# Graph stages written out instead of looped, with the early count builds three blocks later

### What does this kernel compute?

```python
xn = _layernorm(x)
agg = jax.ops.segment_sum(xn[src], dst, num_segments=N)       # N = 3125, 256 columns
h = jax.nn.relu(agg @ W_rel + b_rel + xn @ W_root)            # 512 columns
i, f, g, o = jnp.split(h @ W_ih.T + b_ih + b_hh, 4, axis=-1)
h_lstm = sigmoid(o) * jnp.tanh(sigmoid(i) * jnp.tanh(g))
x = x + h_lstm @ W_fc + b_fc + mix(xn)
x = x + experts(layernorm(x))                                 # routed, top 2 of 8
```

### What does the change do?

The loop over pairs of stages becomes a loop of the program that writes the kernel, so that all stages stand one after the other as straight code, with constants in place of register values, on every engine. On TensorE the six early builds stand ahead of aggregation blocks 5, 8, 11, 14, 17 and 20 instead of 2, 5, 8, 11, 14 and 17.

```diff
@@ def each_stage(eng, body):
     body(Stage(0, 0, 0, TPG, TPG, False))
-    with eng.Fori(0, (FULL_GROUPS - 2) // 2) as i:
+    for i in range((FULL_GROUPS - 2) // 2):
         body(Stage(2 * i + 1, i, 1, TPG, TPG, True))
         body(Stage(2 * i + 2, i + 1, 0, TPG, TPG, True))
     g = FULL_GROUPS - 1
@@ TensorE, stage(s)
                 early = rounds(s.build_tiles, range(EARLY))
                 for it in range(SRC_BLOCKS):
-                    if it % 3 == 2 and it // 3 < len(early):
-                        build(s.g + 1, 1 - s.parity, it // 3)
+                    if it % 3 == 2 and 0 < it // 3 <= len(early):
+                        build(s.g + 1, 1 - s.parity, it // 3 - 1)
```

### What did one profiled run look like?

How to read it: one execution, slowest core, us unless ns; L and a number is a source line. 1 busy time by engine, 2 the same in 40 slices (tenths; PEclk the granted TensorE clock), 3 DMA queues, 4 the chain that set the end, 5 groups by cost and what they waited for, 6 DMA issues and landing times. The chain is left out here.

```text
span 1200.1 us, 26049 instructions
## 1 busy us (share of the span) xinstructions
PE 1038.8 (87%) x8618; PEld 995.7 (83%) x8619; DVE 689.1 (57%) x1803; ACT 525.8 (44%) x1259; POOL 294.5 (25%) x337
## 2 busy tenths in 40 slices
PE   1635899999999999999899999981899999999997
PEld 1425789998988999898899989980899999999997
DVE  6997556656575665657566563223455455555554
ACT  4522243342524434253433424112566666666664
POOL 6100000102021020202101020111255556456633
PEclk9956899999999999999999999655799999999999
DMA  7421000101010110101011010104827663645712
GB/s 245 126 99 58 2 6 22 38 8 45 1 44 10 36 44 2 45 1 44 10 37 36 10 36 1 27 16 138 229 36 186 176 173 55 169 96 130 188 33 36
DMA packets 66315, 80.81 MB, mean 67 GB/s; under 512 B 9334, under 2 KB 57824, under 8 KB 66108
## 3 DMA queue, kind: packets, MB, share of 16 engines
q1 hardware_dynamic: 40924, 48.87, 13.5%
q0 software_dynamic: 25312, 30.80, 11.7%
HBM read 58.16 MB, written 22.37 MB: 67 GB/s over the span
## 5 line engine op out<-in xcount | busy, mean ns | idle before, releaser
L210 PE MATMUL bank<-hTh,w_ihh 128*128 128x250 f32 (+1 forms) x624 | 193.9, 311 | 4.6 <-DVE hTl L1547 4.6
L212 PE MATMUL bank<-hTh,w_ihl 128*128 128x250 f32 (+1 forms) x624 | 180.8, 290 | 0.0
L211 PE MATMUL bank<-hTl,w_ihh 128*128 128x250 f32 (+1 forms) x624 | 180.6, 289 | 0.0
L2020 DVE TENSOR_TENSOR gTl<-bank,gTh 128x256 fp32r<-128x256 f32 x224 | 94.8, 424 | 145.6 <-ACT gTh L1882 139.0
L667 POOL DMA_INDIRECT rows_d<-rows,posu x50 | 63.3, 1266 | 464.4 <-DVE posu L1525 371.8
L875 PE MATMUL bank<-oh_k,oh_a 125*128 125x225 f16 x1050 | 141.5, 273 | 32.5 <-DVE oh_k L1228 32.4
L715 ACT ACTIVATE counts<-bank 128x450 f16<-128x450 f32 x175 | 95.6, 548 | 140.4 <-PE bank L875 134.3
L885 PE MATMUL bank<-counts,xn 128*128 128x250 f16 (+1 forms) x1300 | 153.3, 271 | 2.5 <-issue 2.5
L1228 DVE TENSOR_TENSOR oh_k<-iota_row,k_tab 125x1356 f16<-125x1356 f16 x175 | 149.9, 857 | 0.0
L1876 ACT ACTIVATE bank<-bank,colsT 128x256 f32<-128x256 f32 x224 | 100.1, 447 | 103.3 <-PE bank L212 82.2
L210 PE MATMUL bank<-xTh,w1h 128*128 128x256 f32 x448 | 130.1, 290 | 11.0 <-POOLq L1791 4.5
(11 more groups left out here) (245 smaller groups left out, 2235.1 us busy)
## 6 DMA issues: line engine op xcount, KB each, us to landing
raw_e<-in_L_ffn_W SPq DMA_DIRECT2D x32, 512.0 KB, 6.7
x_blk<-rows_d SPq DMA_DIRECT2D x29, 260.0 KB
w1h<-in_L_ffn_W POOLq DMA_DIRECT2D x7, 1024.0 KB, 9.9
w2h<-in_L_ffn_W POOLq DMA_DIRECT2D x7, 1024.0 KB, 12.9
raw<-in_L_gnn_W_ih SPq DMA_DIRECT2D x6, 512.0 KB, 3.5
xn_row<-xn_d SPq DMA_DIRECT2D x12, 250.0 KB
x_row<-in_x SPq DMA_DIRECT2D x12, 250.0 KB
out<-x SPq DMA_DIRECT2D x12, 250.0 KB
```

The lines of the kernel that those rows point to most:

```text
L210: nc.tensor.matmul(out, lh, rh, start=start, stop=False)
L211: nc.tensor.matmul(out, lh, rl, start=False, stop=False)
L212: return nc.tensor.matmul(out, ll, rh, start=False, stop=stop)
L2020: v_.tensor_tensor(gT[1][:, m, :], g32[m % 2][:, 0:SLOTS], gT[0][:, m, :], ALU.subtract).then_inc(gl_ready, 1)
```

### How fast was the old version?

| what | value |
|---|---|
| median of three executions | 1201.99 us (1198.8 to 1204.92) |
| profiled execution: time | 1202.09 us |
| profiled execution: span | 1200.1 us |
| TensorE matmul busy | 1038.8 us, 87% of the span |
| VectorE busy | 689.1 us, 57% |
| ScalarE busy | 525.8 us, 44% |
| GpSimd busy | 294.5 us, 25% |
| mean granted TensorE clock | 0.933 of full speed |

### What was expected?

The prediction took TensorE to bound the kernel where the change acts. From 1202.0 us it took 7.9 us for the loop's way back and 1.7 us for the moved builds, giving 1192.4; it predicted 1192.5 us, range 1184 to 1200.

### Did it help?

The kernel now needs 1.4% less time.

The kernel went from 1203.45 us (median of 4) to 1185.70 us (median of 4, 1184.69 to 1187.23). The ratio is 0.9858, with a 95% interval of 0.9823 to 0.9893: 1.4% faster. The time lies in the predicted range; the gain, 17.8 us, is nearly twice the 9.6 us of the sum.

A forecast was written before the change was run, and what follows sets the result against it.

The forecast's parts named there:

- the sum: Whole kernel: 1202.0 us less 7.9 us for the loop's way back and 1.7 us for moving the builds, 1192.4 us.
- The jump back: TensorE, ahead of the transposes opening a stage: straight code removes 1.6 us of idle "issue" per loop pass, 7.9 us.
- The move of the builds: TensorE, first build: three aggregation blocks fill its 1.42 us one-hot wait; about 1.2 us returns waiting for the low half.
- the further gain that the prediction named: VectorE and GpSimd chain of a stage: constant waits might also shorten it, by at most 1.2 us in each.
- What the move keeps: TensorE, products needing the aggregate's low half: 0.14 us slack kept in each of twelve stages with early builds, 1.7 us.
- The slow side: Instruction fetch in every stage: fifteen stalls of 1.6 us instead of five, about 1216 us; slower by over 0.5%: 0.07.

### Why was the prediction right, and where its sum was short?

The main cause of the measured outcome is that the jump back to the loop's start is gone, and with it an idle time of 1.5 to 1.8 us at each of four jumps and falls of TensorE's clock. With straight code alone the kernel took 1188.05 us, 14.8 us less than before. The trace places 7.1 us of that in the four stages that ended in a jump, 4.6 us in three stages (1, 7 and 9) whose clock rose from 0.97 to 1.00, and 1.4 us in stage 0. (Stages are counted from 0; stages 0 to 11 take two tiles each, and the loop held stages 1 to 10, two to a pass.) Stages 7 and 9 came right behind a jump. Stage 1 did not, and neither did stage 0, so their 1.8 and 1.4 us are not shown to be the jump's. Straight code also puts constants in place of register values; no run parts that from the jump.

- **The jump back.** The prediction took 7.9 us, five passes of 1.6 us of idle time ahead of the transposes that open a stage. The idle time was read rightly and went as a whole, but there are four jumps in five passes: 6.3 us. The Trainium skill ("Runtime: NRT & Kernel Launch", section "Instruction fetch mechanics") states that instructions are prefetched in sequence and that a taken branch out of the current pages stalls for a fetch. The trace agrees as far as it goes: 1.5 to 1.8 us of idle time at each jump, none between stages in straight code, and a packet of the instruction queue that ends within 0.3 us of the start of each of the four idle times. As none runs through them, that the time is spent on a fetch is not shown.
- **The move of the builds.** The prediction said that the wait for the one-hot would go, and that nearly all of it would come back as a wait for the low half of the aggregate, because VectorE's chain does not start earlier. That is what happened: over stages 0 to 11, 19.8 us fell to 3.1, and 0.7 rose to 11.7. Straight code hardly shortened that chain, the further gain that the prediction named: it took 17.22 us in the stage read, 17.36 before. With the whole change and half of the normalisation put behind the low half in VectorE's order, the new wait vanished from these stages, and they became 16.8 us shorter, which shows what held them.
- **What the move keeps.** The prediction gave it 0.14 us in each of twelve stages, 1.7 us. Where straight code is there already, stages 1 to 10 keep 1.7 us, 0.17 each, so the size held for these. It did not hold for stage 0, which has no earlier stage to normalise and so no chain to wait for: there the wait of 2.3 us went and none came back. Stage 0 lost 3.2 us with the move alone; how much of that is clock (0.91 to 0.94) is not known, as straight code alone, with the wait still there, took 1.4 us off it at the same 0.94. Nor did the size hold for stage 11, which is 2.9 us longer than before, with 2.9 us of waiting for the low half and the clock at 0.93. There GpSimd stood idle for 8.6 us ahead of a store that comes before its part of the normalisation (7.5 us before the change); why is open.
- **The step that failed: the sum priced an idle time by its own length.** It had no term for the clock. Stages 1, 7 and 9 of the kernel before ran at a mean clock of 0.97, and each was about 1.6 us longer than its like at 1.00. All three are at 1.00 after the change, worth some 4.7 us. The trace of the kernel before could have shown it: the prediction took a stage as 51.4 us, the length at full clock and without a jump, while stages 2 to 9 averaged 52.6 us. More idle time showed the price again: with straight code and the early builds two blocks earlier than before, the kernel took 1210.18 us; TensorE waited 2.6 to 2.9 us ahead of the first build, and six of the stages 1 to 10 fell to 0.97 and took 54.0 us where the others took 52.4 to 52.7. So the gain came out at nearly twice the sum, and the time is inside the range because the range was wide, 1.7 us from its lower end.
- **The slow side.** Fifteen stalls of instruction fetch in straight code did not come: "issue" ahead of the transposes is 0.8 us in all, at the first stage, and the instruction queues moved 1.08 MB where the loop's moved 1.14. (The price of 1216 us was also added up wrongly: ten stalls more than five, without a gain elsewhere, make 1218.)

Between the two traces, 6.3 us for the jumps, 4.7 us for the clock of three stages, 3.1 us for stage 0, -2.9 us for stage 11, and a rest of 2.4 us in stages 1 to 10 make the 13.6 us by which stages 0 to 11 are shorter. Some 1.5 us lie outside the stages, and the remaining 2.7 us to the 17.8 us are the distance between the profiled executions and the medians; neither is explained.

### What carries over to other kernels?

Ahead of moving work into an idle gap, read when the engine that feeds the next step gets there without being pushed: the gap reappears at that step, less its slack, and the lever is the feeder's own order of work, which here was worth 34 us (1185.7 to 1151.3, more than half of it in a last stage that ran longer at full clock) where the move was worth 2 to 11. Price an idle time of TensorE with the clock behind it, by comparing like stages at either clock in the trace. Two changes that remove different idle times may both claim the same recovered clock, so their gains do not add.

### What did the runs show of the hardware that was not expected?

Two idle times of 1.5 to 1.8 and 1.4 us with a short piece of work between them (1.5 us in the stage shown) came ahead of a fall of TensorE's clock in two stages of four. With a single idle time, ahead of the first build of stages 1 to 11, the clock fell behind 2.6 us in seven stages of ten, behind 2.1 us in the one stage that had it, not behind 2.9 us in another, and behind 1.5 to 1.9 us in none. In full stages the clock was back within some four microseconds (0.70 and then 1.00 in windows of 4 us). In the last stage of one tile it did not come back: after a wait of 2.6 us TensorE stayed at 0.50, the 1.2 GHz level, from 752 to 784 us while it was busy for every microsecond of it. Where the wait was absent the clock stayed at 1.00 some 27 us into the stage, and then fell to 0.50 as well, with no idle time of TensorE ahead of the fall. Why the clock fell there, and why it stayed low, is open.
